# Rounded three-part products for queries, keys and values, low weights kept in DRAM, and a new order of steps

### What does this kernel compute?

```
h   = layer_norm(x, g1, b1)              # 512 x 256
qkv = h @ Wqkv                           # 256 x 768, then q, k, v of 16 heads of 16
att = softmax(causal(q k^T) / 4) @ v
x   = x + att @ Wproj + b                # then cross-attention, gelu feed-forward
tok = ctx @ W_proj + b_proj
routed = softmax(x tok^T / 16) @ tok     # routing, before the gates u, r and tanh
```

### What does the change do?

Queries, keys and values are computed from rounded parts: high weights times high rows, low weights times high rows, high weights times low rows. ScalarE turns the banks of ln1T twice (f32 and rounded), VectorE subtracts the two. The high weights replace wqkv in place; the low ones are written to DRAM once and loaded in each pass (512 KB for q and k, 256 KB for v) into tiles that other steps use in between. x_ln now shares its memory with the high rows, so the next rows are loaded only after the values are done. The whole ORDER is new: Pv.0 and Pv.1 move from before and after ln3T and the like to between BxT and Broute, Nload_p moves from the head to after Brouted, and the maxima are spread differently. Fourteen transposes of the identity are issued each pass in front of four steps.

```diff
+        wqkv, wqkv_hi = sb_over("wqkv", [P, NF, 3 * D], f32, "wqkv_hi", [P, NF, 3 * D], f32r)
+        x_ln, h1_hi = sb_over("x_ln", [P, NT, D], f32, "h1_hi", [P, NF, T], f32r)
+        hT_a, h1_lo = sb_over("hT_a", [P, NF, T], f32, "h1_lo", [P, NF, T], f32r)
+        hidden_sb = xh.rearrange("p (f u) d -> p f (u d)", f=NF)
...
         ORDER = steps_of(
-            ... Bln3_norm Apv.14 Ahide.15 Apv.15 Anorm.3 Pv.0 Bln3T Pstack1 Btable_gelu Pmax.2 Pmax.3 Bbias_c
-            Bpsn_rstd Pv.1 Bff1.0 Bff1.1 ... Bff2.3 Bpsn_stat.3 Bgates_lows BxT Bpsn_norm Broute
-            Pmax.17 Btok Pmax.18 BrouteT BpsnT Pmax.19 Pmax.20 Bpsn_low Brouted Binn_rstd Bra.0 ...
+            ... Bff2.3 BxT Bpsn_stat.3 Pv.0
+            Pv.1 Bpsn_norm Broute Binn_rstd Pmax.17 Btok Pmax.18 BrouteT BpsnT Pmax.19 Brouted Bpsn_low
+            Binn_stat.0 Nload_p Pmax.20 Binn_norm Aload_x Bua Bra.0 ...
...
-                sp.wait_ge(S["h1"], n("h1", b, 0))
+                sp.wait_ge(S["v_done"], n("v_done", now.batch("P"), 2))
                 sp.dma_start(x_ln[:, :, :], x_v[b[0] + b[1]]).then_inc(S["x_in"], 16)
...
+            def qk_lows(b, _):
+                if now.phase == "fill2":
+                    sp.wait_ge(qkv_out, 32)
+                    sp.wait_ge(gates_out, 48)
+                else:
+                    sp.wait_ge(S["cand_done"], n("cand_done", now.batch("B"), 0))
+                sp.dma_start(wqk_lo.bitcast(f32), d_wqk).then_inc(S["wqk_lo_in"], 16)
+            def v_lows(b, _):
+                sp.wait_ge(S["pv2_turned"], n("pv2_turned", now.batch("B"), NG))
+                sp.dma_start(wv_lo.bitcast(f32), d_wv).then_inc(S["wv_lo_in"], 16)
...
+            def first_parts(b, _):
+                for f in range(NF):
+                    ps = full(act, now, ("ln1T", f))
+                    act.activation(hT_a[:, f, :], ps[:, :], ACT.Identity, scale=col("g1", f), bias=col("b1", f))\
+                       .then_inc(S["h1"], 1)
+                for f in range(NF):
+                    ps = full(act, now, ("ln1T", f))
+                    act.activation(h1_hi[:, f, :], ps[:, :], ACT.Identity, scale=col("g1", f), bias=col("b1", f))\
+                       .then_inc(S["h1_hi_done"], 1)
+            def qkv_high(b, i):
+                if i == 0:
+                    act.activation(wqkv_first_hi, wqkv[:, :, :], ACT.Copy).then_inc(qkv_hi, 1)
+                else:
+                    act.wait_ge(qkv_lo, 2)
+                    act.activation(wqkv_hi[:, :, :], wqkv_first_hi.bitcast(f32), ACT.Copy).then_inc(qkv_hi, 1)
...
+            def first_low(b, _):
+                for f in range(NF):
+                    dve.wait_ge(S["h1_hi_done"], n("h1_hi_done", b, f + 1))
+                    dve.tensor_tensor(h1_lo[:, f, :], hT_a[:, f, :], h1_hi[:, f, :].bitcast(f32), ALU.subtract)\
+                       .then_inc(S["h1_lo_done"], 1)
...
+            def project_h1(use, at):
+                def step(b, _):
+                    if now.phase == "fill0":
+                        pe.wait_ge(qkv_hi, 2)
+                    for f in range(NF):
+                        ps = free(pe, now, b, (use, f))
+                        own = slice(at + f * P, at + f * P + P)
+                        for kt in range(NF):
+                            pe.wait_ge(S["h1_hi_done"], n("h1_hi_done", b, kt + 1))
+                            pe.matmul(ps[:, :], wqkv_hi[:, kt, own], h1_hi[:, kt, :], start=(kt == 0), stop=False)
+                            if now.phase in ("fill2", "loop"):
+                                pe.wait_ge(S["wqk_lo_in"], n("wqk_lo_in", b, -16))
+                            pe.matmul(ps[:, :], wqk_lo[:, kt, own], h1_hi[:, kt, :], start=False, stop=False)
+                        for kt in range(NF):
+                            pe.wait_ge(S["h1_lo_done"], n("h1_lo_done", b, kt + 1))
+                            last = pe.matmul(ps[:, :], wqkv_hi[:, kt, own], h1_lo[:, kt, :], start=False,
+                                             stop=(kt == NF - 1))
+                        last.then_inc(filled(now, (use, f)), 1)
...
                     for kt in range(NF):
-                        last = pe.matmul(ps[:, (t % 2) * D:(t % 2) * D + D], hT_a[:, kt, t * P:t * P + P],
-                                         wqkv[:, kt, 2 * D:3 * D], start=(kt == 0), stop=(kt == NF - 1))
+                        pe.matmul(out, h1_hi[:, kt, tokens], wqkv_hi[:, kt, 2 * D:3 * D], start=(kt == 0), stop=False)
+                        pe.matmul(out, h1_hi[:, kt, tokens], low[:, kt, :], start=False, stop=False)
+                        last = pe.matmul(out, h1_lo[:, kt, tokens], wqkv_hi[:, kt, 2 * D:3 * D], start=False,
+                                         stop=(kt == NF - 1))
...
+            WAITS = {"route": 0, "proj2": 4, "routeT": 4, "routed": 6}
+            def turn_meanwhile(use, ps):
+                for _ in range(WAITS.get(use, 0)):
+                    pe.transpose(ps[:, 0:P], ident[:, :], ident[:, :])
```

More of the change, by code:

```diff
@@ L52, in sb_over @@
             return first, sb(name2, shape2, dt2)
-        wqkv = sb("wqkv", [P, NF, 3 * D])
+        wqkv, wqkv_hi = sb_over("wqkv", [P, NF, 3 * D], f32, "wqkv_hi", [P, NF, 3 * D], f32r)
         wproj_sa = sb("wproj_sa", [P, NG // 2, D])
@@ L106, in build @@
         xh = sb("xh", [P, NT, D])
-        x_ln = sb("x_ln", [P, NT, D])
-        hT_a = sb("hT_a", [P, NF, T])
-        hidden_sb = hT_a
+        x_ln, h1_hi = sb_over("x_ln", [P, NT, D], f32, "h1_hi", [P, NF, T], f32r)
+        hT_a, h1_lo = sb_over("hT_a", [P, NF, T], f32, "h1_lo", [P, NF, T], f32r)
+        hidden_sb = xh.rearrange("p (f u) d -> p f (u d)", f=NF)
         psnT = hT_a
@@ L135, in build @@
         rp_hi = gT_hi[:, 6:8, :]
+        wqk_lo = gT_lo[:, 6:8, :].rearrange("p a (c n) -> p (a c) n", n=2 * D)
+        wv_first_lo = gT_lo[:, 5, :].rearrange("p (c n) -> p c n", n=D)
+        wqkv_first_hi = gT_lo[:, 0:3, :].rearrange("p a t -> p (a t)").rearrange("p (c n) -> p c n", n=3 * D)
         psn_hi, psn_lo, inn_hi, inn_lo = (gT_lo[:, 2 * k:2 * k + 2, :] for k in range(4))
@@ L156, in build @@
         routeT = turned[:, 0, NT * C:NT * C + 2 * P].rearrange("p (i c) -> p i c", c=P)
-        h3_parts, gates = sb_over("h3_parts", [P, 2, NF, T], f32r, "gates", [P, 4, NF, T], f32)
+        h3_parts, gates = sb_over("h3_parts", [P, 4, NF, T], f32r, "gates", [P, 4, NF, T], f32)
         h3_hi, h3_lo = h3_parts[:, 0], h3_parts[:, 1]
+        wv_lo = h3_parts[:, 2, 0, :].rearrange("p (c n) -> p c n", n=D)
         ff_f32 = gates[:, :, :, :].rearrange("p (w k) f t -> p w (k f t)", w=2)
@@ L172, in build @@
         d_k = nc.dram_tensor("d_k", [2, D, T], f32, kind="Internal").ap()
+        d_wqk = nc.dram_tensor("d_wqk", [P, NF, 2 * D], f32, kind="Internal").ap()
+        d_wv = nc.dram_tensor("d_wv", [P, NF, D], f32, kind="Internal").ap()
         d_w = nc.dram_tensor("d_w", [3, P, 2 * NF, D], f32, kind="Internal").ap()
@@ L219, in build @@
         ORDER = steps_of(
[15 rows of a table removed]
[12 rows of a table added]
+            "Pv.1 Bpsn_norm Broute Binn_rstd Pmax.17 Btok Pmax.18 BrouteT BpsnT Pmax.19 Brouted Bpsn_low "
+            "Binn_stat.0 Nload_p Pmax.20 Binn_norm Aload_x Bua Bra.0 Bra.1 Pmax.21 Psplit Nln1_stat.0 Abias_a "
+            "Binn_low BinnT Bua.1 Brb.0 Nln1_stat.1 Nln1_rstd Brb.1 Nln1_stat.2 ActxT Nln1_stat.3 Pnegm Ak2 Bn.0 "
+            "Bu.0 Nln1_norm Bu.1 Aready Bn.1 ")
         NORM = steps_of("Nln1_stat.0 Nln1_stat.1 Nln1_stat.2 Nln1_stat.3 Nln1_rstd Nln1_norm")
-        ORDERS = {"fillx": steps_of("Nload_p") + NORM, "fill0": steps_of("Pln1T Nload_p Pq Pk Pprepare.0 Pstack0 Pstack1 Pload_rest Pv.0 Pv.1") + NORM
-            + maxes(0, NMAX) + steps_of("Psplit Pnegm"),
+        ORDERS = {"fillx": steps_of("Nload_p") + NORM, "fill0": steps_of("Psplit_qkv.0 Pln1T Pln1_low Psplit_qkv.1 Pq Pk Pv.0 Pv.1 Pprepare.0 Pstack0 Pstack1 Nload_p Pload_rest")
+            + maxes(0, NMAX) + steps_of("Psplit Pnegm") + NORM,
             "fill1": (
-            steps_of("Aload_ctx Aload_x") + attend(0, 2) + steps_of("Pln1T Nload_p Pq") + attend(2, 4) + steps_of("Pk") + attend(4, 8)
-            + steps_of("Pstack0") + attend(8, 16) + maxes(0, 2) + attend(16, 18) + steps_of("Pstack1 Aprepare.1 Pv.0 Pv.1") + steps_of("Asplit_gates") + maxes(2, NMAX)
+            steps_of("Aload_ctx Aload_x") + attend(0, 2) + steps_of("Pln1T Pln1_low Pq") + attend(2, 4) + steps_of("Pk") + attend(4, 8)
+            + steps_of("Pstack0") + attend(8, 16) + maxes(0, 2) + attend(16, 18) + steps_of("Pstack1 Aprepare.1 Pv.0 Pv.1 Nload_p") + steps_of("Asplit_gates") + maxes(2, NMAX)
             + steps_of("Psplit Pnegm Abias_a Aready ActxT Ak2 Av2") + NORM)}
@@ L283, in build @@
             ("x_in", 16), ("x_res_in", 16), ("ctx_in", 32),
-            ("h1", NF), ("h2", NF), ("h3", NF), ("psn_done", NF), ("inn_done", NF), ("xT_done", NF),
```

(56 more changed lines are left out.)

### What does the profiler show before the change?

The page is one execution under the profiler, slowest core; times in us unless marked ns, Lnnn a source line. Parts: engine busy times, 40 slices in busy tenths (PEclk is TensorE's granted clock), DMA queues, the critical chain, the costliest instruction groups (busy, mean ns, idle before and its releaser), DMA issues.

```text
span 2220.3 us, 34196 instructions
## 1 busy us (share of the span) xinstructions
PE 2074.9 (93%) x13281; PEld 1362.1 (61%) x13281; DVE 1510.6 (68%) x2956; ACT 1028.7 (46%) x1625; POOL 522.3 (24%) x722
## 2 busy tenths in 40 slices
PE   4789999999999999999999999999999999999996
PEld 2344756657475665747566575766657576665765
DVE  4365767767676776767677676776767677766544
ACT  1335454553545455354544535455453545446332
POOL 1122041321304132130412303131230414113121
PEclk8569999999999999999998989999999999999998
DMA  7422212131221213122121312212131220210101
GB/s 181 128 73 78 67 57 62 51 105 40 88 67 54 65 51 105 40 88 67 52 67 51 105 40 88 67 42 76 51 105 39 89 67 32 77 42 10 39 11 38
DMA packets 89808, 147.27 MB, mean 66 GB/s; under 512 B 16176, under 2 KB 38896, under 8 KB 89648
## 3 DMA queue, kind: packets, MB, share of 16 engines
q1 hardware_dynamic: 87344, 136.71, 20.2%
q0 software_dynamic: 2304, 8.39, 1.1%
HBM read 100.49 MB, written 43.52 MB: 65 GB/s over the span
## 4 chain that ended last, share of the span: by engine, by line
PE 80%; DVE 7%; ACT 6%; POOL 2%; issue 2%; SPq 1%; DMA 1%; DVEq 0%; ACTq 0%; POOLq 0%
PE bank L1161 8%; PE acc L1282 6%; PE bank L1321 6%; PE bank L1334 4%; PE bank L1149 4%; PE wide L1223 4%; PE wide L1270 4%; PE bank L1355 3%; PE wide L1293 3%; PE bank L1244 3%; DVE negm L967 3%; PE bank L1309 3%; PE bank L1359 3%; PE bank L1356 3%; PE bank L1170 2%
## 5 line engine op out<-in xcount | busy, mean ns | idle before, releaser
L793 ACT ACTIVATE probs<-wide 128x1024 f32<-128x1024 f32 (+2 forms) x384 | 322.7, 882 | 276.4 <-PE wide L1270 216.4
L967 DVE TENSOR_REDUCE negm<-wide 128x2 f32<-128x768 f32 (+3 forms) x352 | 384.6, 1121 | 43.3 <-PE wide L1231 41.1
L651 POOL TENSOR_TENSOR rstd<-ve,neg_half 128x4 f32<-128x4 f32 x96 | 97.6, 1016 | 1035.4 <-DVE ve L924 1035.1
L682 POOL TENSOR_SCALAR_AFFINE_SELECT probs<-probs 128x512 f32<-128x512 f32 x256 | 170.7, 667 | 602.5 <-ACT probs L793 601.1
L1223 PE MATMUL wide<-k_st,q_st 48*128 48x128 f32 (+3 forms) x1024 | 191.7, 415 | 25.5 <-DVE negm L967 14.3
L1282 PE MATMUL acc<-probs,v_sa 128*32 128x512 f32 (+3 forms) x2048 | 188.1, 451 | 5.0 <-POOL probs L682 4.9
L1270 PE MATMUL wide<-q_st,k_st 50*128 50x512 f32 (+3 forms) x1024 | 171.1, 382 | 19.9 <-ACT probs L793 10.9
L1270 PEld LDWEIGHTS wide<-q_st,k_st 50*128 50x128 f32 x1024 | 94.3, 189 | 144.2 <-ACT probs L793 74.8
L949 DVE TENSOR_TENSOR parts<-bank,parts 128x512 fp32r<-128x512 f32 x64 | 43.6, 683 | 172.4 <-ACT parts L744 169.3
L1355 PE MATMUL bank<-wff_hi,gT_hi 128*128 128x256 f32 x512 | 149.2, 291 | 0.0
L1223 PEld LDWEIGHTS wide<-k_st,q_st 48*128 48x128 f32 x1024 | 95.4, 202 | 80.3 <-DVE negm L967 41.8
(11 more groups left out here) (194 smaller groups left out, 4460.6 us busy)
## 6 DMA issues: line engine op xcount, KB each, us to landing
q_st<-d_q SPq DMA_DIRECT2D x192, 128.0 KB, 3.2
k_st<-d_k SPq DMA_DIRECT2D x192, 128.0 KB, 3.5
gT_hi<-d_w SPq DMA_DIRECT2D x48, 512.0 KB, 4.2
d_q<-parts SPq DMA_DIRECT2D x64, 256.0 KB, 2.2
d_k<-parts SPq DMA_DIRECT2D x64, 256.0 KB, 2.0
x_ln<-in_x_dram SPq DMA_DIRECT2D x16, 512.0 KB, 4.0
xs<-in_x_dram SPq DMA_DIRECT2D x16, 512.0 KB, 4.5
out_dram<-gates POOLq DMA_DIRECT2D x16, 512.0 KB, 3.4
```

The lines of the kernel that those rows point to most:

```text
L682: pool.affine_select(out=block, in_=block, compare_op=ALU.is_ge, fill=0.0, base=0, pattern=[[0, HG], [1, P]], channel_multiplier=-1).then_ ...
L793: act.activation(heads.rearrange("p (r i) t -> p r i t", i=2), ps[:, :, 0:len(pairs) * w].rearrange("p i (r t) -> p r i t", t=w), ACT.Exp, ...
L967: dve.tensor_reduce(negm[:, qb, h:h + 2 * per].rearrange("p (m e) -> p e m", e=2), ps[:, :, 0:per * w].rearrange("p a (h w) -> p a h w", w ...
```

### How long did it take before?

| what | value |
|---|---|
| median of three runs (lowest, highest) | 2227.43 us (2219.93, 2229.64) |
| the profiled execution: its own time, its span | 2222.02 us, 2220.3 us |
| busy: PE, PEld, DVE, ACT, POOL | 93%, 61%, 68%, 46%, 24% |
| chain that ended last, by engine | PE 80%, DVE 7%, ACT 6%, POOL 2% |
| one loop pass (from one sequence's routing scores at 1038.35 us to the next at 1166.23 us) | 127.9 us |
| PE busy in 1008 to 1136 us | 123.88 of 128 us |
| granted clock in the thirteen stretches of 128 us from 240 us on, in order | 0.99 six times, then 1.00, 0.95, 0.95, 0.97, 1.00, 0.96, 1.00 |
| granted clock in 0 to 60, 60 to 120, 120 to 180 us | 0.82, 0.64, 0.72 |

### Did it help?

Faster: a run takes 0.64% less time than it did.

The changed kernel takes 2208.75 us (median of 5 runs, 2206.25 to 2211.78) against 2220.91 us of the kernel before in the same comparison (5 runs, 2218.20 to 2229.64). The ratio is 0.9936 with a 95% interval of 0.9911 to 0.9961, so it is faster by 0.6%, less than a third of what was forecast. (The fourteen transposes of each pass stand in front of three steps, not four: the entry for the routing's scores is 0.)

What follows compares the result with a forecast made beforehand. TensorE was taken to bound the loop, busy 123.88 of 128 us. From 2227 us, 35 us for shorter passes and 20 us of clock came off, 8 us for start and new waits were added: 2180 us, between 2147 and 2209.

Steps and rivals of the forecast that it cites:

- The products save 2.2 us a pass: Rounded matmuls replacing f32 products: queries and keys save 1.6 us a pass, the values 0.6 us, together 2.2 us.
- The values fill the 1.11 us wait ahead of the routing's scores: TensorE waits 1.11 us before the routing's scores; the values products put before them were to fill that.
- Fourteen transposes cost 1.9 us and fill 0.8 us of waits: Fourteen identity transposes a pass at 0.14 us each cost 1.9 us; some 0.8 us should fall into waits.
- Most of the 25 us lost to the clock come back, I count 20: Five of thirteen stretches lose some 5 us each to low clock after the 1.11 us wait; 20 us counted as regained.
- 5 us of new waits: Cost over the whole kernel from later rows, low weights and banks held for a second reading: 5 us.
- 3 us more at the start: Before the first queries the weights must be split, costing about 3 us.

### Why was the prediction wrong?

The forecast was 2180 us, 47 us below the 2227 us then known; against 2220.91 us, measured beside it, the kernel became faster by 12 us. The direction was right. That the time lies just inside the range owes to the range's width: the gain is a quarter of the one forecast. **The main cause of the measured outcome: the change lets TensorE keep its full clock through the loop, which is worth 27 us there and about 30 in all, and its rounded data flow wins some 17 us more, but its new order of steps gives 34 us back.** Each part has a run of its own. The kernel before with nothing but twelve identity transposes a pass put into its two waits took 2191.8 us (2222.55 us without them). The rounded data flow in the old order, with the same transposes, took 2175.0 us. The change as it is, with the new order and fourteen transposes, takes 2208.75 us.

Point by point:

- "The products save 2.2 us a pass." Measured 1.94 us: with plain f32 products in the changed kernel a pass was 130.68 us instead of 128.74, and the kernel took 2238.9 us. This step was nearly right. In the old order 1.1 us of it reached the end of the pass.
- "The values fill the 1.11 us wait ahead of the routing's scores." They do, the wait is gone. But their old places are empty now: the first two feed-forward steps, which stood behind values, take 3.75 us, against 2.91 us with the values in the old place. And eight transposes in the old wait do as much for the clock.
- "Fourteen transposes cost 1.9 us and fill 0.8 us of waits." They take 1.8 us of the stream, but without them other waits grow: the clean pass without any of them was 128.35 us, so the net cost is 0.4 us and not 1.1. The four ahead of the second output projection are free. Without any, three of thirteen passes lost clock again, two of them behind the projection's wait.
- "Most of the 25 us lost to the clock come back, I count 20." 27 us were lost in the thirteen passes, and all came back. The 25 us rest on five stretches at 0.95 to 0.97, but the list of stretches holds four such, and they lost 17 us. The other 10 us stood in the six stretches at 0.99, which the prediction left out: six passes lost 1.7 to 2.0 us each behind the projection's wait of 0.66 us, which the transposes there reduce to 0.27 us.
- **The step that failed is the price of the new order: the prediction put it at "5 us of new waits", 0.3 us a pass, and at nothing in TensorE's own stream.** By its terms a clean pass should have gone from 127.88 to 126.0 us, with TensorE busy for about 123.5 us and idle for 2.5 us (123.75 - 2.2 + 1.9, and 4.13 - 1.11 - 0.8 + 0.3). It went to 128.74 us, busy for 124.9 and idle for 3.85. Of these 2.7 us the new order with its transposes holds 2.0 us: the same data flow took 126.74 us a pass in the old order. The rest is the data flow's own cost and the products' term, which was sized a little too well. Over all passes and the end, the order's part is the 34 us. The prediction took the new list for the old one with two steps moved. It is a new arrangement of nearly every step, in a loop where TensorE is busy 97% of the time.
- "3 us more at the start": the first routing scores came 2.3 us earlier. At the end, though, no later sequence's values are left to fill the wait ahead of the scores. At 2046 us, where one of the last passes begins, it is 1.11 us again, the clock is 0.66 over the 10 us behind it, and the last two passes are 3.0 us longer than before. The clock is not all of that: the kernel before also lost it in one of these two passes (0.96 over the first of them). In the old order, with the rounded data flow, the two took 219.0 us, against 224.7 us in the new one.

```profile
2046.00:2056.00 10.00, 9.53 (x50) 8.26 (x51) 2.91 (x9) 1.86 (x7) 1.02 (x1) 0.66 0.56 208
```

Where the order's 2.0 us a pass lie is known in part only. Less than a third is waiting: TensorE is idle 3.85 us a pass in the new order and 3.3 us in the old one, and busy 124.9 against 123.4 us. Counted from each matmul's start to the next one's, the first feed-forward product takes 13.16 us a pass against 11.92 in the old order. Of these 1.2 us, 0.8 lie in its first two steps and 0.4 go with the maxima that stand alone between its steps. Putting those back in pairs did give the 0.4 us, but the pairs wait for VectorE, and the pass won only 0.1 us. The wait ahead of the last weighing of the values grew from 0.17 to 0.97 us, yet all weighings of a pass with their waits take 11.6 us against 11.9, so it does not lengthen the pass by itself. The ten transposes at the routing cost 0.4 us. The rest is spread over steps none of which was tried alone. This part stays open.

### What carries over to other kernels?

Look for the clock before looking for work to remove: mark each stretch where the granted clock falls, find the wait just ahead of it, fill that wait with matmuls whose result nobody reads, and measure, since not every wait costs clock. In this kernel twelve transposes of the identity gave 1.3% and cost nothing. Test a new order and a new data flow apart: here the data flow alone with the old order is 1.5% faster than both together, and the sum hid a loss larger than the gain. And when a step is moved into a gap, ask what it may have hidden where it stood.

### What did the runs show of the hardware?

Waits of TensorE as short as 0.66 us and 1.11 us, in a loop that is otherwise 97% busy, were followed by 1.2 GHz: eight microseconds at a mean granted clock of 0.79 around the first, ten microseconds at 0.50 after the second. It did not happen each time: in 4 of 13 passes after the longer wait and in 6 of 13 after the shorter one. With the two filled, so that 0.2 to 0.3 us were left of them, it happened in none of 13 passes. The length of a wait does not decide it alone. The changed kernel waits 0.97 us ahead of the last weighing of the values in each of its 13 passes and lost no clock in any of them:

```profile
1122.00:1132.00 10.00, 9.83 (x66) 6.38 (x66) 8.64 (x14) 7.14 (x12) 2.98 (x4) 1.00 0.64 157
```

And with plain f32 products in it, one of 13 passes lost clock (0.79 over eight microseconds) with no wait over 0.31 us just ahead. What else decides stays open. The Trainium skill, "TensorE: Matmul & The Clock Gate", section "HAM oscillation — how this bites in real kernels", describes falls of the clock behind DMA waits several times longer; the trace agrees that waits can bring the low clock, and shows it at far shorter ones.

An f32 product of 512 columns took 0.91 us in the queries (3.63 us for four), and its three rounded matmuls 0.70 us by their steps of 0.23 us, 0.75 us measured over the four (2.98 us). Rounding in three parts is thus worth 18% of such a product at full clock, if the parts are at hand.

In the changed kernel, behind matmuls that use a part of the array (the weighings, 128*32), the first full-array matmul of 512 columns is followed by the next one after 0.34 us instead of 0.23 us (1088.53 to 1088.87 us in the queries). The Trainium skill, "TensorEngine Tiling (Array Packing)", section "Key Properties", says that a change of tiling mode drains TensorE. The trace does not show that this is the reason: the first values product stands behind full-array transposes and is slower by nearly as much (1156.94 to 1157.14 us, 0.20 instead of 0.12 us).
